# Local attention and experts on one core: a ring of twelve value rows in place of two windows of ten, and the work beside the batches laid out anew

### Which function is being tuned?

```python
# layer norm, then q, k, v = x @ w.T + b, one (32, 56, 56) plane per image and head
k_unf = _unfold(k)                      # the 49 neighbours of each pixel, zeros outside the image
v_unf = _unfold(v)
logits = jnp.einsum('ndhw,ndkhw->nkhw', q, k_unf) * scale
attn = jax.nn.softmax(logits, axis=1)
out = jnp.einsum('nkhw,ndkhw->ndhw', attn, v_unf)
x = x + out @ wo.T + bo
...
t = t + _L0_ffn_ref(_ln_t(t), ...)      # softmax gate, top 2 of 8, gelu(xf @ w1 + b1) @ w2 + b2, weighted sum
```

### What does the change do?

The window of values becomes a ring of twelve rows (three bands of four) of ten columns, 120 partitions, in one buffer. The first and last three of the ten rows that a band needs lie in the neighbouring bands' slots. After a band's values have been used in two batches (a part), the four rows of the next band but one are loaded over the oldest, so that there are twelve smaller loads a band, in three parts. The scores are written in the ring's order of rows: 120 columns rather than 100, masked where a row isn't in the window, by one of three masks. Where the window wraps around the ring's end, the score product of a tile is cut in two runs of rows. The token rows and their positions have four buffers. Some work of VectorE, GpSimd and TensorE stands beside other batches; on TensorE the transpose at the head of k = 0 stands at the tail of k = 5 before it. 

```diff
-KK = KS * KS
+KR = KS + 2
+KK = KR * KS
...
-        xn2 = sb("xn2", [P, 2, 2, ROW])
-        pos = sb("pos", [P, 2, 4], mybir.dt.int32)
+        xn2 = sb("xn2", [P, 4, 2, ROW])
+        pos = sb("pos", [P, 4, 4], mybir.dt.int32)
...
-        v_win = sb("v_win", [P, 2, NT, C])
+        v_win = sb("v_win", [P, NT, C])
...
+            def load_values(used, part):
+
+                if used % NB == NB - 2:
+                    bands = [None]
+                elif used % NB == NB - 1:
+                    bands = ([None] if used < 0 else []) + [used + 1, used + 2]
+                else:
+                    bands = [used + 2]
+                first, tiles = 2 * U0[part], 2 * UNITS[part]
+                for count in due(values_weighted, BATS * used + G * (part + 1), sp):
+                    sp.wait_ge(values_weighted, count)
+                for n in bands:
+                    if n is None:
+                        slot, at, step = NB % 3, 0, 0
+                    else:
+                        slot, at, step = n % NB % 3, (ROWS * n + HALO * (n // NB) + HALO) * PW * C, PW * C
+                        for count in due(v_stored[n % 2], 64 * (n // 2 + 1), sp):
+                            sp.wait_ge(v_stored[n % 2], count)
+                    for r in range(ROWS):
+                        sp.dma_start(v_win[KS * (ROWS * slot + r):KS * (ROWS * slot + r + 1), first:first + tiles],
+                                     bass.AP(v_pad.tensor, at + step * r + QS * C * first, [[C, KS], [QS * C, tiles], [1, C]])
+                                     ).then_inc(v_rows_loaded[part], 16)
...
-                    for count in due(values_weighted, j.lin(BATS), sp):
-                        sp.wait_ge(values_weighted, count)
-                    w_at = b.row(NB) * (PW * C)
-                    for r in range(KS):
-                        sp.dma_start(v_win[KS * r:KS * r + KS, b.parity],
-                                     bass.AP(v_pad.tensor, w_at + r * PW * C, [[C, KS], [QS * C, NT], [1, C]])
-                                     ).then_inc(v_window_loaded[b.parity], 16)
+                if j.c >= 1 and j.inside:
+                    load_values(j.c - 1, 2)
...
-                    if k == 0 and n.inside:
...
-                        turn(xn, ps_tr).then_inc(ln1_turned, 1)
...
+                        first = (ROWS * (j.c % NB) - HALO) % KR
+                        runs = [(0, min(KS, KR - first), first)] + ([(KR - first, KS, 0)] if KR - first < KS else [])
...
-                            for t in range(2):
-                                keys = bass.AP(k_pad[:].tensor, row + (g * KFLAT + 2 * QS * pair + QS * t), [[G * KFLAT, P], [PW, KS], [1, KS]])
-                                qs = q_bd[:, j.parity, g, 2 * pair + t].rearrange("p h q -> p (h q)")
-                                mm = pe.matmul(ps_s[k % 2][HG * QQ * t:HG * QQ * (t + 1), u], qs, keys, start=False, stop=(u == UNITS[k // G] - 1))
+                            for r0, r1, at in runs:
+                                for t in range(2):
+                                    keys = bass.AP(k_pad[:].tensor, row + r0 * PW + (g * KFLAT + 2 * QS * pair + QS * t),
+                                                   [[G * KFLAT, P], [PW, r1 - r0], [1, KS]])
+                                    qs = q_bd[:, j.parity, g, 2 * pair + t].rearrange("p h q -> p (h q)")
+                                    mm = pe.matmul(ps_s[k % 2][HG * QQ * t:HG * QQ * (t + 1), u, KS * at:KS * (at + r1 - r0)], qs, keys,
+                                                   start=False, stop=(u == UNITS[k // G] - 1 and r1 == KS))
...
+                    n3 = j.at(3)
+                    if k == 5 and n3.inside:
...
+                        turn(xn, ps_tr).then_inc(ln1_turned, 1)
...
-                if at == 1 and o.inside:
+                if at == 3 and o.inside:
                     for count in due(attention_projected, o.lin(1, 1)):
...
-                if at == 13 and n3.inside:
+                if at == 8 and n3.inside:
...
-                if at in (21, 22) and n3.inside:
-                    h = at - 21
+                if at in (17, 18) and n3.inside:
+                    h = at - 17
...
-                    if k in (1, 2) and n1.inside:
-                        g = k - 1
+                    if k in (0, 2) and n1.inside:
+                        g = k // 2
...
-                    o = j.at(-3)
-                    if k in (3, 4) and o.inside:
+                    o = j.at(-4 if k == 1 else -3)
+                    if k in (1, 3, 4, 5) and o.inside:
...
-                        h = k - 3
-                        for i in range(2):
+                        for h, i in (((0, 0), (0, 1), (1, 0))[k - 3] if k > 1 else (1, 1),):
```

More of the change, by code:

```diff
@@ L163, in build @@
         gb_sb = sb("gb_sb", [P, 1, E])
-        mask_in = sb("mask_in", [P, 1, KK])
-        mask_sb = sb("mask_sb", [P, UNITS[0], KK], BF16)
+        mask_in = sb("mask_in", [P, 3, KK])
+        mask_sb = sb("mask_sb", [P, 3, UNITS[0], KK], BF16)
         id_bf = sb("id_bf", [P, P], BF16)
@@ L276, in build @@
         v_stored = [sem(f"v_stored{p}", 64 * NBANDS // 2) for p in range(2)]
-        v_window_loaded = [sem(f"v_window_loaded{p}", 16 * KS * NBANDS // 2) for p in range(2)]
+        v_rows_loaded = [sem(f"v_rows_loaded{r}", 16 * ROWS * (1 + NIMG * (NB + 1))) for r in range(len(UNITS))]
         x1_stored = [sem(f"x1_stored{p}", 16 * NBANDS // 2) for p in range(2)]
-        tokens_dispatched = [sem(f"tokens_dispatched{p}", 64 * NBANDS // 2) for p in range(2)]
+        tokens_dispatched = [sem(f"tokens_dispatched{p}", 64 * NBANDS // 4) for p in range(4)]
         scores_made = sem("scores_made", NBAT)
@@ L417, in _ @@
                 sp.dma_start(dst[:, 0], bass.AP(src.tensor, 0, [[0, P], [1, n]])).then_inc(weights_loaded, 16)
-            sp.dma_start(mask_in[:, 0], mask).then_inc(weights_loaded, 16)
+            sp.dma_start(mask_in[:], mask).then_inc(weights_loaded, 16)
             sp.dma_start(base_sb[:, 0], bass.AP(first_slot.tensor, 0, [[0, P], [1, E]])).then_inc(weights_loaded, 16)
@@ L473, in body @@
                     sp.dma_start(band_tokens(out, b.lin(BT * C)), x1_sb[0:HT, b.parity]).then_inc(x1_stored[b.parity], 16)
+                if j.c >= 1 and j.inside:
+                    load_values(j.c - 1, 1)
                 b = j.at(2)
@@ L483, in body @@
                                 v_sb[r * W:(r + 1) * W, b.parity, h, :]).then_inc(v_stored[b.parity], 16)
[L484 to L492, removed]
-                    for count in due(values_weighted, j.lin(BATS), sp):
-                        sp.wait_ge(values_weighted, count)
-                    w_at = b.row(NB) * (PW * C)
-                    for r in range(KS):
-                        sp.dma_start(v_win[KS * r:KS * r + KS, b.parity],
-                                     bass.AP(v_pad.tensor, w_at + r * PW * C, [[C, KS], [QS * C, NT], [1, C]])
-                                     ).then_inc(v_window_loaded[b.parity], 16)
+                if j.c >= 1 and j.inside:
+                    load_values(j.c - 1, 2)
+                if j.c == -1:
+                    for count in due(v_pads_stored, n_vz, sp):
+                        sp.wait_ge(v_pads_stored, count)
+                    for count in due(v_stored[0], 64, sp):
+                        sp.wait_ge(v_stored[0], count)
+                if j.c >= -1 and j.at(1).inside:
+                    load_values(j.c, 0)
+                if j.c == -1:
+                    load_values(j.c, 1)
+                    load_values(j.c, 2)
             run(sp, body)
@@ L511, in _ @@
             sp.wait_ge(table_steps, 1)
-            for p in range(2):
+            for p in range(4):
                 sp.wait_ge(tokens_dispatched[p], totals[id(tokens_dispatched[p])])
@@ L594, in body @@
                         pe.matmul(ps_s[k % 2][:, 0:UNITS[k // G]].rearrange("p u c -> p (u c)"), id_bf[:],
-                                  mask_sb[:, 0:UNITS[k // G]].rearrange("p u c -> p (u c)"), start=True, stop=False)
+                                  mask_sb[:, j.c % NB % 3, 0:UNITS[k // G]].rearrange("p u c -> p (u c)"), start=True, stop=False)
                         row = j.key_row(NB) * PW
+                        first = (ROWS * (j.c % NB) - HALO) % KR
+                        runs = [(0, min(KS, KR - first), first)] + ([(KR - first, KS, 0)] if KR - first < KS else [])
                         g = k % G
@@ L621, in body @@
                             pe.wait_ge(heads_low, count)
-                        if kb == 0:
-                            for count in due(v_window_loaded[b.parity], b.turn(16 * KS, 16 * KS)):
-                                pe.wait_ge(v_window_loaded[b.parity], count)
+                        if kb % G == 0:
+                            loads = (NB + 1) * (b.c // NB) + b.c % NB + 3
+                            for count in due(v_rows_loaded[kb // G], 16 * ROWS * loads):
```

(66 more changed lines are left out.)

### Where does the old version spend its time?

The page is one execution under the profiler, slowest core; times in us unless marked ns, Lnnn a source line. Parts: engine busy times, 40 slices in busy tenths (PEclk is TensorE's granted clock), DMA queues, the critical chain, the costliest instruction groups (busy, mean ns, idle before and its releaser), DMA issues.

```text
span 2182.5 us, 71635 instructions
## 1 busy us (share of the span) xinstructions
PE 1892.7 (87%) x25216; PEld 1623.3 (74%) x25217; DVE 1141.3 (52%) x4030; ACT 924.8 (42%) x3389; POOL 1139.0 (52%) x1166
## 2 busy tenths in 40 slices
PE   2688888888888888888888888739999999999996
PEld 2576777767776767677677767629999999999996
DVE  2255555655665565556556654544445445554443
ACT  1344434444443444444444443324444444444443
POOL 0245554555555555555655554545555555555554
PEclk8688888888888888888888887659999999999998
DMA  2687656566656664655575556457777777777774
GB/s 89 104 145 126 122 125 121 120 120 121 124 118 124 129 113 111 127 122 118 118 127 127 111 123 103 90 166 158 161 163 160 158 163 162 162 159 159 160 165 78
DMA packets 248061, 286.59 MB, mean 131 GB/s; under 512 B 23961, under 2 KB 212697, under 8 KB 247536
## 3 DMA queue, kind: packets, MB, share of 16 engines
q1 hardware_dynamic: 206528, 228.02, 47.5%
q0 software_dynamic: 41280, 55.11, 16.1%
HBM read 200.36 MB, written 85.19 MB: 131 GB/s over the span
## 4 chain that ended last, share of the span: by engine, by line
PE 41%; DMA 22%; issue 17%; DVE 9%; SPq 4%; ACT 2%; POOL 2%; POOLq 1%; another core or an unknown queue 0%; DVEq 0%; ACTq 0%
DMA out<-f_y,f_id 18%; PE ps_o L629 8%; PE ps_vy L703 7%; PE ps_s L603 7%; PE ps_vy L663 4%; PE ps_t L613 4%; PE ps_qk L564 4%; PE ps_qk L571 3%; PE ps_vy L687 3%; DVE w L927 2%; POOL out L1280 2%; ACT s_sb L1083 2%; DMA v_win<-v_pad 2%; PE ps_s L594 1%; DVE st L804 1%
## 5 line engine op out<-in xcount | busy, mean ns | idle before, releaser
L1280 POOL DMA_INDIRECT out<-f_y,f_id x212 | 343.4, 1620 | 340.5 <-DMA out<-f_y,f_id 259.1
L1208 POOL TENSOR_TENSOR s_sb<-s_sb,rs 128x300 f32<-128x300 f32 x336 | 195.0, 580 | 569.8 <-DVE rs L969 561.5
L1083 ACT ACTIVATE s_sb<-ps_s,mx 128x100 f32<-128x100 f32 x784 | 263.5, 345 | 319.4 <-DVE mx L957 243.3
L629 PE MATMUL ps_o<-pT,v_win 100*32 100x16 f32 x12544 | 241.2, 193 | 171.2 <-issue 110.2
L730 PE MATMUL pf_h<-f_xT,f_w 128*128 128x256 f32 x1696 | 385.5, 380 | 3.7 <-DMA f_w<-in_W 2.5
L629 PEld LDWEIGHTS ps_o<-pT,v_win 100*32 100x32 f32 x12544 | 186.6, 121 | 259.9 <-issue 190.5
L730 PEld LDWEIGHTS pf_h<-f_xT,f_w 128*128 128x128 f32 x1696 | 315.1, 190 | 43.5 <-DMA f_w<-in_W 2.9
L957 DVE TENSOR_REDUCE mx<-ps_s 128x3 f32<-128x300 f32 x336 | 133.5, 397 | 364.1 <-PE ps_s L603 359.0
L1041 DVE CAST f_hh<-f_h 128x512 fp32r<-128x512 f32 x212 | 105.0, 495 | 309.7 <-ACT f_h L1170 212.3
L1170 ACT ACTIVATE f_h<-pf_h,b_sb 128x256 f32<-128x256 f32 x424 | 177.7, 470 | 183.9 <-PE pf_h L730 102.4
L1247 POOL DMA_INDIRECT slots<-xn,pos x224 | 221.6, 989 | 58.1 <-issue 53.3
(11 more groups left out here) (134 smaller groups left out, 3896.1 us busy)
## 6 DMA issues: line engine op xcount, KB each, us to landing
v_win<-v_pad SPq DMA_DIRECT2D x560, 140.0 KB
f_w<-in_W SPq DMA_DIRECT2D x106, 512.0 KB
f_x<-slots SPq DMA_DIRECT2D x106, 272.0 KB
x_in<-in_x SPq DMA_DIRECT2D x56, 224.0 KB, 12.9
v_pad<-v_sb SPq DMA_DIRECT2D x224, 56.0 KB
x_res<-in_x SPq DMA_DIRECT2D x56, 224.0 KB, 6.5
out<-x_sb SPq DMA_DIRECT2D x56, 224.0 KB, 6.5
slots<-xn,pos POOLq DMA_INDIRECT x224
```

The source lines that it names most:

```text
L629: mm = pe.matmul(ps_o[kb % 2][D * hh:D * hh + D, :, QS * (2 * u + t):QS * (2 * u + t + 1)], v_win[0:KK, b.parity, 2 * (U0[kb // G] + u) + ...
L1083: mm = act.activation(s_sb[:, kb, t, :], ps_s[kb % 2][:, t], ACT.Exp, bias=mx[:, kb, t:t + 1], accum_out=sm[:, kb, t:t + 1])
L1208: pool.tensor_tensor(s_sb[:, kb, 0:n, :], s_sb[:, kb, 0:n, :], rs[:, kb, 0:n].unsqueeze(2).broadcast_to([P, n, KK]), ALU.mult).then_inc(pr ...
L1280: pool.indirect_dma_start(out, bass.IndirectOffsetOnAxis(ap=f_id[:, i.slot(4), h, :], axis=0), f_y[:, i.parity, h, :], None, compute_op=AL ...
```

### What were the times without the change?

| | |
|---|---|
| measured, median of 3 | 2197.12 us (2192.54 to 2202.39) |
| profiled execution, its own time | 2184.35 us, span 2182.5 us |
| busy over the span: PE, PEld, DVE, ACT, POOL | 1892.7, 1623.3, 1141.3, 924.8, 1139.0 us |
| 100 to 1,450 us (bands): PE busy, granted clock, DMA share | 1143.98 us, 0.83, 0.61 |
| 1,560 to 2,180 us (experts): PE busy, granted clock, DMA share | 605.18 us, 0.99, 0.74 |
| dispatch of token rows, L1247 on POOL | x224, mean 989 ns |
| product with the inverse sums, L1208 on POOL | x336, mean 580 ns |

### What did the forecast say?

TensorE was taken as the busiest engine in attention (1,144 of 1,350 us, clock 0.83). Costs of about 90 us, perhaps 15 hidden, against about 145 us removed gave net 70 us less: 2,128 us, range 2,035 to 2,245.

### Did it help?

The edit saved 5.3% of the run time.

The kernel after took 2076.57 us (median of 10, 2066.22 to 2102.16) against 2194.14 us before: a ratio of 0.9468, 95% interval 0.9438 to 0.9499, or 118 us less.

What follows compares the result with a forecast made beforehand.

Steps and rivals of the forecast that it cites:

- The dip and the clock: Attention bands: TensorE runs short of work, then runs at 0.50 to 0.65 speed; a third of 230 us, 77, returns.
- What makes the gaps: Bands' dips: come at the burst of ten 140 KB window loads and where GpSimd holds two dispatches of about 1 us.
- The cost of the split scores: Score products in 36 of 56 bands: 56 more matmuls each with loads, some 40 ns apiece, 81 us added.
- The issue gaps and v_win: Value products: half of 110 us of issue gaps (55) and 14 us of waits for v_win go.
- The strongest other side: Value products: gaps are TensorE's instruction supply, split scores' 75 to 90 us stand alone, 2,275 us; chance of slower 0.26.
- The 10 us for rows wider by a fifth: Mask product and softmax: 20% wider, 10 us more on TensorE; the rest runs on engines with room.

Runs made afterwards that it cites:

- the layout alone: Kernel before with its old windows and loads, only the new places of work beside the batches and four token-row buffers: 2132.03 us, ratio 0.9721.
- half of q put back: Kernel after with only the first half of GpSimd's q product moved back from k = 0 to k = 1: 2135.14 us, ratio 0.9767.

### Why was the prediction right, and where its steps missed?

**The main cause.** The change is faster by 118 us (ratio 0.9468) because of two of its parts together: the ring of value rows, and the dispatches of token rows laid one to a batch (beside k = 1, 3, 4 and 5) where there were two beside k = 3 and two beside k = 4. With only these two, and everything else beside the batches where it was, the kernel took 1,998 us against 2,201 us of the kernel before (ratio 0.908). The ring alone took 2,153 us (0.980), the new dispatches alone 2,137 us (0.968). The granted clock between 110 and 1,220 us was 0.85 before, 0.86 with either part alone and 0.93 with both. The rest of the layout gives 79 us back.

**The dip and the clock: right.** The prediction said that each band has a stretch in which TensorE runs short of work and then goes on at half clock, and that the change would win back part of it. Between 110 and 1,220 us the granted clock went from 0.85 to 0.92, that is from a share of some 30% of the time at the lower of its two levels (1.2 and 2.4 GHz) to some 16%, and the time lost to it in the bands from 197 to 97 us. The prediction had 77 us for this term and it was, by this estimate, 100. A matmul of the output projection, which stands right behind the dip, went from a mean of 449 ns to 343 ns. The Trainium skill's page "TensorE: Matmul & The Clock Gate" tells in "HAM oscillation — how this bites in real kernels" of a loop in which each pass idles and then starts on the slow clock; this trace agrees, with 0.90 us busy of 2.00 in a band of the kernel before (826 to 828 us) and then 0.64 and 0.50 of full speed.

**What makes the gaps: wrong.** The prediction put the burst of the window's loads first and named GpSimd's dispatches beside it. With four rows in place of ten loaded per window, the other six left as they were, and nothing else changed, the DMA share fell from 0.62 to 0.37 and the gaps in the value products stayed (97.2 us before, 98.2 us). With the dispatches alone moved (and the four buffers that this needs) they went from 188 to 57 in number, and with them alone put back in the kernel after from 75 to 130. Of the 169 short gaps (0.3 to 0.8 us) of the kernel before, between 200 and 1,200 us, 167 lie beside a dispatch or begin within 0.5 us of its end. It isn't each dispatch: in the kernel after, all 64 short gaps are beside the one at k = 3, where 46 of the 50 matmuls around it are the short ones of the value products, and none beside the 133 at k = 1, 4 and 5. Two close together there, as before, bring some three gaps, one brings 1.5. By what way a dispatch holds up TensorE's stream no run here shows.

**The traffic has an effect of its own: not foreseen in this form.** With the full windows of values loaded, TensorE has single gaps of 5.8 us (before), 5.9 us (the layout alone) and 7.4 us (the dispatches alone); with little window traffic no gap put down to issue, over the same 110 to 1,220 us, exceeds 0.6 us, in six kernels (four rows of ten, the ring alone, the dispatches put back, the kernel after, ring with dispatches, half of q put back). The long gaps look like a shortage of TensorE's own instructions: in the three kernels named, all 45 gaps over 0.8 us end 1.2 to 2.1 us behind a 16 KB packet of the queue that carries instructions, though only 11 to 12% of all moments lie that far behind one. That is argued from the traces; no run varied it alone. The two parts bring more together (9.2%) than one by one (2.0% and 3.2%), and the traces show what each leaves: the ring alone 72 us of short gaps, the dispatches alone 62 us of long ones, and each a clock of 0.86, where both together have 0.93. Traffic alone, with four rows of ten, was worth 29 us. The ring brought 40 us although its split costs 27; some 16 us are an earlier start (the first output projection at 91.3 us, not 107.8). What brings the remainder isn't settled.

**The cost of the split scores: mis-sized.** The prediction had 40 ns for each of 2,016 added matmuls, 81 us. The split by itself in the kernel before cost 27 us (ratio 1.0123, 1.0085 to 1.0162), 13 ns each. In the kernel after a batch of three pairs shows a like price in the chain of waits: 12 score matmuls unsplit in 0.71 us, 24 split in 0.91 us, 17 ns for each added one. The 76 ns of busy time that the estimate came from was not the price of one more short one.

**The issue gaps and v_win: right in direction.** 55 us of gaps and 14 us of waits for v_win were to go; 77 us (110.2 to 32.7) and all of the waits for v_win went.

**What was left out of the sum.** Nothing was put down for the rest of the layout, and it costs 79 us: 1,998 us without it, 2,077 us with it (86 us by each one's ratio to the kernel before on the same chip). It costs this only beside the ring: with the old windows the whole layout (0.972) is no slower, clear of noise, than the new dispatches alone (0.968). Nor was the earlier start of the bands, 15 us, in the sum. And the prediction's sentence that the order of TensorE's own work doesn't change is wrong, as a transpose moved from the head of k = 0 to the tail of k = 5; its share was not measured. TensorE's wait for the copied probabilities rose from 28 to 104 us. At the head of each band VectorE's gate product of 4 elements per partition takes 2.9 us where it took 1.1, as it ends only with two GpSimd operations put back to back (a sum of 1.28 us and a product of 1.68); the maximum of the scores waits behind it. The Trainium skill's page "SBUF — State Buffer" says in "SBUF: two separate sides" that GpSimd and a VectorE instruction with two inputs in SBUF take a shared pair of ports by an exclusive lock, for the whole instruction; the trace agrees here: started 0.04 us after the first of the two, VectorE's product ended 0.03 us after the second. But putting GpSimd's product alone back to k = 1 made the kernel slower, 2,135 us: a variance of VectorE beside the next such product then took 2.15 us in place of 1.64, and the dip came right before the output projection (439 ns a matmul, not 343). So the long gate product is one sign of the 79 us and not their cause by itself, and the product's old place helps only with VectorE's old order; which single line of the new order is at fault wasn't tried.

**The strongest other side.** The rival was that the gaps are TensorE's own instruction supply, worsened by more instructions, so that the time is 2,275 us. The kernel after has more instructions (75,935 against 71,635) and a third of the idle time in gaps (30.0 us against 97.2), so more instructions did not make them worse. For the short gaps, which are most of them, that rival is out; only the few long ones look like late instructions, and those went with the window traffic. The number came close to the kernel after with its dispatches put back, 2,252 us, for another reason.

The 10 us for rows wider by a fifth were not measured by themselves. Two readings were off without effect on the sum: the experts' stage is 98% busy at a clock of 0.99, not 99% busy, and the window traffic fell by 44 MB, not 48.

In sum, the term for the split was too large by about 54 us, those for the clock and the gaps were too small by 23 and 22 us, and the cost of the rest, 79 us, was missing. These overlap (the rest's dip is in the clock too) and partly cancelled: the forecast was 69 us less, the measurement 118 us, inside the range. The direction rests on a mechanism that was right, fewer dips and a higher clock; that the number came as near as it did is in part luck.

### What carries over to other kernels?

When the fullest engine shows short gaps that no wait explains, set their times beside the instructions of the other engines; here 167 of 169 lay beside an indirect DMA, and spreading those, four of them over four batches, was worth 3%. Look at what runs right behind a dip: with the dip ahead of the output projection's long matmuls TensorE was idle 11.1% of the time at a clock of 0.86 (2,135 us), with it at the head of the band 11.6% at 0.92 (2,077 us). And take a change of many parts apart even when it wins: here two parts alone bring 9.2%, all of them 5.3%.

### What did the runs show of the hardware that was not expected?

- A dispatch of 112 token rows by indirect DMA (1.0 us on GpSimd) goes with gaps of about 0.5 us each in TensorE's stream of short matmuls (38 in 0.49 us), some three in a band where two dispatches follow each other, at a DMA share of 0.37 as at 0.62.
- Gaps of 0.8 to 7.4 us without a visible wait appear only with the full window traffic: 22 between 110 and 1,220 us at a DMA share of 0.70, none at 0.29 to 0.37. All 45 of three kernels end 1.2 to 2.1 us behind a 16 KB packet of the instruction queue.
- One more float32 score matmul of 30 or 70 columns with its load costs 13 ns in the whole kernel (9 to 18), while the profile gives such an instruction a mean of 240 ns.
- A VectorE product of 112 x 4 elements took 147 ns at the least and 2,909 ns at the most, by what GpSimd did meanwhile.
